# Where the drain of each layer's attention turns one block of probabilities, on one Trainium2 core

### Which function is being tuned?

```python
DIM, DEPTH, HEADS, DIM_HEAD, WINDOW = 128, 6, 16, 64, 32
DIM_INNER = int(DIM * 4 * 2 / 3)                 # 341
...
def local_attention(q, k, v):                    # windows of 32 keys, each looks one window back
    ...
    sim = jnp.einsum('bhwie,bhwje->bhwij', bq, bk2) * QK_SCALE
    sim = jnp.where(mask, -jnp.finfo(sim.dtype).max, sim)
    attn = jax.nn.softmax(sim, -1)
    out = jnp.einsum('bhwij,bhwje->bhwie', attn, bv2)
    return out.reshape(b, h, n, d)
...
def ffn_layer(x, g, bln, W1, b1, W2, b2):
    mu = x.mean(-1, keepdims=True)
    var = ((x - mu) ** 2).mean(-1, keepdims=True)
    xn = (x - mu) / jnp.sqrt(var + 1e-05) * g + bln
    hg = xn @ W1 + b1
    a, gate = jnp.split(hg, 2, -1)
    return a * jax.nn.gelu(gate, approximate=False) @ W2 + b2
```

### What was edited?

In step j = 1 of the drain the turn of the probabilities moves on TensorE from behind the first up-projection and the y turn to ahead of them. On ScalarE its copy moves from behind the Gelu table's load to behind the step's exponential. Nothing is added or removed.

```diff
@@ tensor, iteration @@
                     if tail and j == 1:
+                        turn_probabilities()
                         pe.wait_ge(S["mlp_weights"], layer * 48 + 48)
                         pe.wait_ge(S["u_taken"], passed((layer + 1) * N * 2))
                         up(0, 0, 0, True)
...
-                    if live(3):
+                    if live(3) and not (tail and j == 1):
                         turn_probabilities()
@@ scalar, iteration @@
                     if tail and live(2):
                         exponential()
-                    if live(3) and not (tail and j == 1):
+                    if live(3):
                         take_probabilities()
...
                     if tail and j == 1:
                         nc.scalar.preload_act_table(ACT.Gelu)
-                        take_probabilities()
                         gelu(0, 0, 0, True)
                         gelu(0, 0, 1, True)
```

### Where does the old version spend its time?

One profiled execution on the slowest core, in us unless ns is written; L12 is line 12 of the kernel. 1 busy time (PEld: TensorE's weight loads), 2 busy tenths in 40 slices (PEclk: granted clock), 3 DMA queues, 4 the chain that ended last, 5 costly groups with the idle time before them and its releaser, 6 DMA issues.

```text
span 3788.2 us, 154809 instructions
## 1 busy us (share of the span) xinstructions
PE 3703.6 (98%) x61527; PEld 2344.1 (62%) x61527; DVE 3167.4 (84%) x5396; ACT 2837.9 (75%) x6448; POOL 2546.8 (67%) x2454
## 2 busy tenths in 40 slices
PE   8999999999999999999999999999999999999999
PEld 5666666666556666556666466665566665566664
DVE  6886668999869999779999689998699997799996
ACT  7885768888658888568888488887488885688883
POOL 4552347888648888458888278886388885588882
PEclk9999999999999999999999999999999999999999
DMA  2000000000000000000000000000000000000000
GB/s 81 0 0 1 0 1 1 0 6 0 1 24 1 6 0 0 24 2 0 6 0 1 24 2 0 6 0 1 24 1 0 6 0 24 2 0 6 0 1 23
DMA packets 11813, 25.71 MB, mean 7 GB/s; under 512 B 2268, under 2 KB 6536, under 8 KB 10896
## 3 DMA queue, kind: packets, MB, share of 16 engines
q1 hardware_dynamic: 11664, 23.59, 1.8%
HBM read 21.49 MB, written 2.10 MB: 6 GB/s over the span
## 4 chain that ended last, share of the span: by engine, by line
PE 81%; DVE 2%; ACT 1%; issue 1%; POOL 0%; DVEq 0%; POOLq 0%; ACTq 0%
PE banks L1379 19%; PE banks L1360 19%; PE banks L1437 9%; PE banks L1418 9%; PE banks L1368 9%; PE banks L1339 6%; PE banks L1392 5%; PE banks L1348 3%; DVE w_t L1607 1%; PE banks L1469 1%; PE banks L1327 1%; PE banks L1319 0%; PE banks L1268 0%; POOL w_t L1238 0%; DVE w_ss L1647 0%
## 5 line engine op out<-in xcount | busy, mean ns | idle before, releaser
L1222 POOL TENSOR_TENSOR w_t<-w_t 128x512 f32<-128x512 f32 x768 | 980.1, 1285 | 378.2 <-DVE w_t L1607 284.0
L1607 DVE TENSOR_TENSOR w_t<-banks,w_tab 128x512 f32<-128x512 f32 x1512 | 944.3, 685 | 215.3 <-ACT w_sq L1761 207.5
L1238 POOL TENSOR_TENSOR w_t<-w_t,w_rn 128x512 f32<-128x512 f32 x768 | 785.6, 1044 | 258.3 <-ACT w_rn L1803 250.6
L1360 PE MATMUL banks<-w_qk,w_xs 128*128 128x512 f32 x1512 | 812.3, 619 | 1.0 <-issue 0.9
L1379 PE MATMUL banks<-w_vo,w_xs 128*32 128x256 f32 x12096 | 811.0, 385 | 1.2 <-issue 1.2
L1368 PEld LDWEIGHTS banks<-ident,w_t 128*128 128x128 f32 x3072 | 381.0, 140 | 419.4 <-issue 401.3
L1754 ACT ACTIVATE w_us<-banks 128x512 f32<-128x512 f32 x756 | 450.3, 596 | 162.5 <-PE banks L1379 157.9
L1368 PE MATMUL banks<-ident,w_t 128*128 128x128 f32 x3072 | 461.5, 273 | 14.1 <-POOL w_t L1238 11.7
L1379 PEld LDWEIGHTS banks<-w_vo,w_xs 128*32 128x32 f32 x12096 | 316.2, 109 | 230.0 <-issue 66.1
L1647 DVE TENSOR_REDUCE w_ss<-w_sq 128x16 f32<-128x1024 f32 x378 | 457.7, 1211 | 0.0
L1418 PE MATMUL banks<-w_us,w_prT 128*32 128x128 f32 x10752 | 411.1, 273 | 10.9 <-ACT w_prT L1779 6.9
(11 more groups left out here) (227 smaller groups left out, 5972.8 us busy)
## 6 DMA issues: line engine op xcount, KB each, us to landing
w_qk<-w_qk_in SPq DMA_DIRECT2D x6, 1024.0 KB, 4.8
w_v<-w_v_in SPq DMA_DIRECT2D x6, 512.0 KB, 5.7
w_o<-w_o_in SPq DMA_DIRECT2D x6, 512.0 KB, 6.4
m_w<-m_w_in SPq DMA_DIRECT2D x6, 342.0 KB
xT<-x_in SPq DMA_DIRECT2D x4, 512.0 KB, 5.9
out<-kept SPq DMA_DIRECT2D x8, 256.0 KB, 2.0
m_w<-m_w_in SPq DMA_DIRECT2D x6, 171.0 KB
r_tab<-r_tab_in SPq DMA_DIRECT2D x1, 512.0 KB
```

The lines of the kernel that those rows point to most:

```text
L1222: nc.gpsimd.tensor_tensor(v1, v1, v2[:, :, ::-1, :], ALU.add).then_inc(S["added"], 1)
L1238: nc.gpsimd.tensor_tensor(v1, v1, rn[j % 2][:, i * HALF:(i + 1) * HALF].unsqueeze(2) .broadcast_to([P, HALF, WD]), ALU.mult).then_inc(S["n ...
L1360: nc.tensor.matmul(banks[:, i, :], x[:], wqk[:, i * INNER + hh * C:i * INNER + (hh + 1) * C], start=True, stop=True).then_inc(S["qk"], 1)
L1607: nc.vector.tensor_tensor(dst[j % 2][:, i * C:(i + 1) * C].rearrange("p (h d) -> p h d", d=WD), src, tab[:, 2 * t + cs, i * WD:(i + 1) * W ...
```

### How fast was the old version?

| | before |
|---|---|
| median time | 3788.84 us |
| profiled execution: its own time, its span | 3790.01 us, 3788.2 us |
| PE busy | 3703.6 us (98%) |
| VectorE (DVE) busy | 3167.4 us (84%) |
| ScalarE (ACT) busy | 2837.9 us (75%) |
| GpSimd (POOL) busy | 2546.8 us (67%) |
| PE in the chain that ended last | 81% |
| mean granted clock | 0.997 |
| Gelu table loads, each layer one | 6, of 1283 ns |
| first and last of them start | 1021.1 and 3711.0 us |

### What did the forecast say?

It took the kernel to be bound by TensorE's instruction stream, busy 98% of the span. Per layer 1.15 + 0.60 less about 0.2 is 1.55 us, six times that 9.3; 3788.8 - 9.3 = 3779.5 us, range 3776.5 to 3785.0.

### Did it help?

Change in run time: -0.25%.

The kernel takes 3776.99 us after the change, a median of 8 runs (3775.09 to 3779.58); the kernel before, run beside it, took 3787.14 us (8 runs, 3785.74 to 3790.89). The ratio is 0.9975, with a 95% interval of 0.9966 to 0.9983: faster by 10.15 us, between 6.4 and 12.9. The profiled execution took 3777.07 us with a span of 3775.3 us and a mean granted clock of 0.999.

A forecast was written before the change was run, and what follows sets the result against it.

The forecast's parts named there:

- ScalarE's order, copy behind table load: Drain, step j = 1: TensorE's 1.30 us stop before the product exists because the copy stands behind the 1.28 us Gelu load.
- the turn fits into TensorE's first stop: Before the first up-projection in step j = 1: the 0.60 us turn fits into TensorE's 1.13 us wait for ScalarE's normalised chunk.
- the copy into ScalarE's: On ScalarE in step j = 1: the copy fits into the 0.75 us in which ScalarE waits for the totals.
- The sum of a layer: Each layer's drain: 1.15 us of wait plus 0.60 for the turn less about 0.2 for the y tile, 1.55 us.
- a wait of 1.15 us: TensorE before the product with the values: mean wait for the copied probabilities over six layers, 6.9 us in all, removed.
- 0.60 for the turn: TensorE in the drain: the turn moves into the first stop, so TensorE reaches the product 0.60 us earlier.
- 0.2 for the add of the y tile: Before the product: VectorE's add of the y tile ends last and, with a hand-over, takes about 0.2 us off the gain.
- all six layers gain alike: All six drains: each layer was counted at 1.55 us, six times that being 9.3 us.
- the shift lasts: Behind the product: TensorE's work waits for nothing of that length, so the product's earlier start, 1.65 us, should last.
- The way to the other side: Drain: up-projection 0.60 us late per layer, copy's stop replaced by an equal Gelu or VectorE wait; 3792.4 us, slower 0.03.

### Why was the prediction right?

It forecast 9.3 us less, 3779.5 us; 10.15 us less and 3776.99 us were measured. Of the 2.5 us between the two times 1.7 are the kernel before, which took 3787.14 us beside the change and 3788.84 us when the forecast was made.

The main cause: before the change TensorE's product with the values waited in each drain for a copy that ScalarE did only behind its 1.28 us Gelu table load, 1.30 us in five layers and 6.9 us in all; after it no wait for the copy is left. A drain, measured from TensorE's turn of the first MLP chunk to its turn of the third, took 13.48 us in five layers before and takes 11.93 or 11.94 us in four after.

- That ScalarE's order, copy behind table load, held TensorE: right. A 1.06 us operation put between the load and the copy of the kernel before lengthened every drain at the full clock by 0.95 to 0.99 us; with the copy alone moved ahead of the load five of the drains shrank by about 0.9 us each and the kernel took 3782.73 us instead of 3786.96. With the turn alone moved the kernel took 3786.97 us, no difference, while TensorE's stop in front of the product grew by the 0.44 us that it had saved.
- That the turn fits into TensorE's first stop, and the copy into ScalarE's: right. TensorE's stop ahead of the first up-projection shrank from 1.13 to 0.69 us, ScalarE's ahead of the logarithm of the totals from 0.75 to 0.27, and the up-projection and the table load stayed in their places.
- The sum of a layer, a wait of 1.15 us plus 0.60 for the turn less 0.2 for the add of the y tile, 1.55 us: the total came out (13.48 to 11.93 us in layers 2, 4 and 5) by luck, as two terms were wrong against each other. The turn is worth 0.44 us, not 0.60: its four matmuls overlap the one ahead of them, and the row's duration is not the time that they add. The wait is 1.30 us, not the mean of 1.15: that mean was pulled down by the last layer's 0.38 us, where TensorE arrived late, because its first up-projection started 0.61 us later than in the other layers and then ran at a lower granted clock (0.54 in that stretch), and not because ScalarE was earlier. What is left in front of the product is 0.19 us, against 0.2. So 1.30 + 0.44 - 0.19 = 1.55 us is what a layer gained.
- That all six layers gain alike: only nearly. In the first layer 0.34 us is left in front of the product, and its drain is 1.40 us shorter. In the last it is 2.36 us shorter, but 1.29 of that is the clock. The kernel with the turn alone moved, in which the copy still holds the product, had the same late up-projection there at the full clock, and its drain took 13.62 us where the kernel before took 14.91; so without the lower clock the last drain gains about 1.07 us (13.62 - 12.55), an estimate from these two runs.
- That the shift lasts: right. The six drains together are 9.95 us shorter, and the time fell by 10.15. Less the 1.29 us of clock, about 8.7 us are the mechanism, against the 9.3 forecast.
- The way to the other side, a late up-projection and an equal wait for Gelu or VectorE further on: neither came. A 1.06 us operation put ahead of the first Gelu of the changed kernel started that Gelu 0.97 us later and cost 0.17 us a drain, so there was about 0.8 us to spare.

The load itself took 1283 ns in each of the six drains before the change. The Trainium skill, "ScalarE: Activation LUTs", section "What ACT_TABLE_LOAD costs", states about 1283 ns, and the trace agrees; it adds about 1380 ns of drain for every switch to a different set, which this trace doesn't show: the inverse ended at 1021.11 us, the load began at 1021.13, ended at 1022.41, and the copy began at 1022.42.

### What carries over to other kernels?

An engine's order is a dependency that no semaphore shows: look for a short operation that another engine waits for behind a long one that it doesn't need, and move it ahead of it, into a wait that the engine has anyway. Of two such moves one may be worth nothing singly: the producer's (TensorE's turn) was worth 0 alone and 0.64 us a drain with the consumer's (ScalarE's copy) moved. Take what a row of pipelined matmuls adds from the chain that ended last (0.44 us for a turn of the same size in the kernel before), not from its duration (0.60), and look at a group's waits one by one before taking their mean.

### What did the runs show of the hardware that was not expected?

Behind some of TensorE's stops its granted clock fell, which made a drain up to 1.7 us longer. Granted clock and busy time of TensorE in stretches of time (from:to us, length, busy and matmuls, clock as a share of 2.4 GHz, then DMA share and GB/s), in the kernel with TensorE's turn alone moved, second layer, where a stop of 1.74 us ends at 1559.05:

```profile
1557.00:1559.00 2.00, 0.31 (x8) 1.00 0.00 0
1559.00:1563.60 4.60, 4.55 (x37) 0.63 0.00 0
1563.60:1568.00 4.40, 3.91 (x46) 1.00 0.01 4
```

and in the kernel before with a 1.06 us operation added ahead of the copy, third layer, where a stop of 2.24 us ends at 2101.34:

```profile
2099.20:2101.30 2.10, 0.00 (x0) 1.00 0.00 0
2101.30:2106.00 4.70, 4.66 (x39) 0.64 0.01 3
```

The clock fell, for part of the stretch behind the stop, to the lower of its two levels (1.2 GHz), within about 1 us after TensorE went on (in the first case it was still 1.00 until 1560.0 us and 0.50 from 1560.6 us); that drain took 15.22 us instead of 13.48. In the kernel before, the last layer's first up-projection was hit in the same way, behind a stop of 1.14 us; it took 3.60 us instead of 1.94, and TensorE came late to the product:

```profile
3707.00:3709.30 2.30, 0.78 (x4) 1.00 0.00 0
3709.30:3713.00 3.70, 3.69 (x6) 0.54 0.00 0
```

```profile
3709.31 3.60 PE L1339 MATMUL banks<-logv,m_w 128*114 128x512 f32 x4 [1.14 <-ACT logv L1736]
...
3714.28 0.43 PE L1418 MATMUL banks<-w_us,w_prT 128*32 128x128 f32 x8 [0.38 <-ACT w_prT L1779]
```

In the kernel with the operation added ahead of the copy it happened in three of six drains. In layers 1 and 3 it lengthened the drain by another 1.6 us each; the last layer's, hit in the kernel before too, took 15.05 us against 14.91. Together its six drains are 8.2 us longer than those of the kernel before, of the 9.6 us measured.

That the stops cause the falls isn't shown. Most stops of these lengths were followed by none: the other five drains of the kernel before had stops of 1.13 and 1.30 us at the full clock. And in the kernel before the clock also fell near 354 us, ahead of the six layers, where TensorE's stops in the 10 us before were 0.30 and 0.25 us. In the changed kernel, and in the changed kernel with an operation added ahead of its first Gelu, no drain had a fall; in the kernel with the copy alone moved the last one had, behind a stop of 1.14 us. Each is a single profiled execution, so whether the shorter stops make the change's drains safe from it stays open, as does what is left between about 8.7 us of mechanism and the 10.15 measured, whose interval (6.4 to 12.9) holds both.
